# Transposing probabilities and normalised rows by DMA instead of on TensorE, in a fused attention and feed-forward kernel

### What does this kernel compute?

```python
qkv = x @ W_qkv.T + b_qkv
q, k, v = jnp.split(qkv, 3, axis=-1)
q = q * scaling                      # 16 heads of 64, blocks of 64 tokens
attn = softmax(einsum('bhnld,bhnmd->bhnlm', qb, kb), axis=-1)
out = einsum('bhnlm,bhnmd->bhnld', attn, vb)
x = layernorm(x + (out @ W_out.T + b_out))
gate = einsum('bsd,hd->bsh', x, wg); up = einsum('bsd,hd->bsh', x, wu)
h = silu(gate) * up                  # hidden 3072
x = layernorm(x + einsum('bsh,dh->bsd', h, wd))
```

### What does the change do?

Both transposes leave TensorE and ScalarE. SyncE issues a DMA with `transpose=True` from SBUF to SBUF for each unit of probabilities (256 KB) and each group of 128 normalised rows (256 KB), in the same queue as the reloads and write-backs of weight tiles. `pT` has two buffers, and the attend matmuls wait for the DMA's semaphore, as do the first gate/up tile of a stage, and VectorE before it writes `pm` or `x1b` again. The write-back of a tile is issued when the loop over tiles is three tiles further. The scores no longer wait for x1's transposes to leave `ps_s`.

```diff
-        pT = sb("pT", 1024)
+        pT = sb("pT", 2 * 1024)
@@ SyncE
-            for tile in TILES:
+            def transpose_x1(a):
+                if a > 0:
+                    sq.wait_ge(p_u, MCH * a)
+                for l in range(4):
+                    g = 4 * a + l
+                    sq.wait_ge(v_nb, g + 1)
+                    sq.dma_start(out=x1T[:].rearrange("p (k j) -> p k j", j=512)[:, :, l * 128:(l + 1) * 128],
+                                 in_=x1b[:, (g % 2) * E:(g % 2 + 1) * E], transpose=True).then_inc(d_xt[g % 2], 16)
+
+            def transpose_p(a, c):
+                n = NU * a + c
+                o = (n % 2) * 1024
+                if n >= 2:
+                    sq.wait_ge(p_o, n - 1)
+                sq.wait_ge(v_p, 2 * n + 2)
+                sq.dma_start(out=pT[:, o:o + 1024].rearrange("p (q m) -> p q m", m=128),
+                             in_=pm[:, o:o + 1024], transpose=True).then_inc(d_pt[n % 2], 16)
+
+            for c in range(NU):
+                transpose_p(0, c)
...
+            for i, tile in enumerate(TILES):
+
+                before = TILES[i - RING] if i >= RING else None
+                step = before if before and before[0] == "gu" else None
+                if step and step[2] == 0:
+                    transpose_x1(step[1])
+                if i >= 3 and is_kept(TILES[i - 3]):
+                    keep(TILES[i - 3])
+                if not is_cast(tile):
+                    load(tile)
+                c = unit_at(soft_slot, step[2]) if step else None
+                if c is not None and step[1] + 1 < NS:
+                    transpose_p(step[1] + 1, c)
@@ TensorE
             def scores(a, c):
                 n = NU * a + c
-                if c > 0:
+                if n > 0:
                     tn.wait_ge(v_sub, 2 * n)
-                elif a > 0:
-                    tn.wait_ge(a_xt, 4 * a)
...
-            def transposes(a, c):
+            def attend(a, c):
                 n = NU * a + c
+                o = (n % 2) * 1024
                 if n > 0:
                     tn.wait_ge(a_o, n)
-                tn.wait_ge(v_p, 2 * n + 2)
-                for q in range(8):
-                    o = (n % 2) * 1024 + q * 128
-                    i = tn.transpose(ps_t[:].bitcast(BF16)[:, q * 128:(q + 1) * 128],
-                                     pm[:, o:o + 128], ident[:])
-                i.then_inc(p_t, 1)
-
-            def attend(a, c):
-                n = NU * a + c
-                tn.wait_ge(a_t, n + 1)
+                tn.wait_ge(d_pt[n % 2], 16 * (n // 2 + 1))
...
-            def x1_transposes(a, l):
...
             def gate_up(s, j):
                 if j == 0:
-                    tn.wait_ge(a_xt, 4 * (s + 1))
+                    for i in range(2):
+                        tn.wait_ge(d_xt[i], 16 * 2 * (s + 1))
@@ ScalarE
-            def transposed(a, c):
...
-            def x1_transposed(a, l):
...
@@ VectorE
                 if n >= 2:
-                    v.wait_ge(p_t, n - 1)
+                    v.wait_ge(d_pt[n % 2], 16 * (n // 2))
...
                 if g >= 2:
-                    v.wait_ge(p_xt, g - 1)
+                    v.wait_ge(d_xt[b], 16 * (g // 2))
```

More of the change, by code:

```diff
@@ L41, in soft_slot @@
     return 2 * c + 5
-def t_slot(c):
-    return 2 * c + 6
 def o_slot(c):
@@ L182, in build_nc @@
         d_x = [sem("d_x%d" % i) for i in range(4)]
+        d_xt = [sem("d_xt%d" % i) for i in range(2)]
+        d_pt = [sem("d_pt%d" % i) for i in range(2)]
         d_y = [sem("d_y%d" % i) for i in range(4)]
@@ L186, in build_nc @@
         d_keep = [sem("d_keep%d" % i) for i in range(RING)]
[L188 to L192, removed]
+        p_v, p_q, p_k, p_s, p_o = (sem("p_" + n) for n in ("v", "q", "k", "s", "o"))
+        p_w, p_g, p_u, p_d = (sem("p_" + n) for n in ("w", "g", "u", "d"))
+        a_v, a_q, a_k, a_e, a_o = (sem("a_" + n) for n in ("v", "q", "k", "e", "o"))
+        a_th = sem("a_th")
         v_init, v_max, v_sub, v_sum, v_rc, v_p = (sem("v_" + n) for n in ("init", "max", "sub", "sum", "rc", "p"))
@@ new lines, in transpose_p, with keep @@
+            def transpose_p(a, c):
[8 more added lines that the diff above has]
+                transpose_p(0, c)
+            def keep(tile):
+                kept = wqk_s if tile[0] == "qk" else wgu_s
+                sq.wait_ge(d_cast[slot(tile)], LANDED[tile])
+                sq.dma_start(out=kept[tile[2]], in_=ring_of(tile)).then_inc(d_keep[slot(tile)], 16)
@@ L242, in _, with load @@
+            def load(tile):
                 kind, s, c = tile
-                kept = wqk_s if kind == "qk" else wgu_s
                 at = keep_at(kind, c)
[L245 to L253, removed]
+                if s == at + 1:
+                    first = (kind, at, c)
+                    sq.wait_ge(d_keep[slot(first)], KEPT[first])
+                wait_slot_free(sq, tile)
+                sq.dma_start(out=ring_of(tile),
+                             in_=(wqk_s if kind == "qk" else wgu_s)[c]).then_inc(d_load[slot(tile)], 16)
@@ L474, in attend @@
                                       vt[:, l * E + h * 64:l * E + (h + 1) * 64],
-                                      pT[:, (r * 4 + l) * 128:(r * 4 + l + 1) * 128],
+                                      pT[:, o + (r * 4 + l) * 128:o + (r * 4 + l + 1) * 128],
                                       start=True, stop=True)
@@ L560, in attention @@
                     scores(a, c)
-                c = unit_at(t_slot, j)
-                if c is not None:
-                    transposes(a, c)
                 if j >= 22:
@@ L577, in _ @@
                 queries_keys(0, c)
-                transposes(0, c - 2)
                 scores(0, c)
@@ L581, in _ @@
             for c in range(NU - 2, NU):
-                transposes(0, c)
                 attend(0, c)
@@ L587, in _ @@
                 values(1, l)
-            for l in range(4):
-                x1_transposes(0, l)
             for s in range(NS):
@@ L599, in _ @@
                 down(s, 0)
-                if more:
-                    x1_transposes(a, 0)
                 down(s, 1)
@@ L604, in _ @@
                     project(a, 2)
-                    x1_transposes(a, 1)
                 down(s, 2)
@@ L608, in _ @@
                     project(a, 3)
-                    x1_transposes(a, 2)
                 down(s, 3)
-                if more:
-                    x1_transposes(a, 3)
         @block.scalar
@@ L687, in attention @@
                     queries_keys(a, c)
-                c = unit_at(t_slot, j)
-                if c is not None:
-                    transposed(a, c)
             ac.wait_ge(d_const, 16 * 3)
@@ L703, in _ @@
                 queries_keys(0, c)
-                transposed(0, c - 2)
                 attended(0, c - 2)
@@ L707, in _ @@
             for c in range(NU - 2, NU):
-                transposed(0, c)
                 attended(0, c)
@@ L711, in _ @@
                 values(1, l)
-            for l in range(4):
-                x1_transposed(0, l)
             for s in range(NS):
@@ L721, in _ @@
                         attention(a, j)
-                if a < NS:
-                    for l in range(4):
-                        x1_transposed(a, l)
         @block.vector
```

### Where does the old version spend its time?

One profiled execution on the slowest core, in us unless ns is written; L12 is line 12 of the kernel. 1 busy time (PEld: TensorE's weight loads), 2 busy tenths in 40 slices (PEclk: granted clock), 3 DMA queues, 4 the chain that ended last, 5 costly groups with the idle time before them and its releaser, 6 DMA issues.

```text
span 1642.0 us, 24085 instructions; the slowest of 8 cores (1619.3 to 1642.0 us)
## 1 busy us (share of the span) xinstructions
PE 1573.6 (96%) x8448; PEld 724.7 (44%) x8448; DVE 838.5 (51%) x1314; ACT 422.2 (26%) x609; POOL 217.2 (13%) x317
## 2 busy tenths in 40 slices
PE   4869999999799999999999999999999999999997
PEld 1434444444344444444444444444444444444443
DVE  1662566526555267543664446643665536644433
ACT  1412342023330233202440134302342024411110
POOL 2040113211202001022001210022000220002001
PEclk9867899999999999999999999999999999999999
DMA  9782799339933375414451243513444144312411
GB/s 156 140 139 42 145 172 190 109 81 212 231 87 122 89 211 162 116 52 143 141 156 64 89 143 129 154 52 104 143 137 119 52 141 141 129 65 83 150 63 52
DMA packets 57124, 201.35 MB, mean 123 GB/s; under 512 B 6192, under 2 KB 10288, under 8 KB 55984
## 3 DMA queue, kind: packets, MB, share of 16 engines
q0 software_dynamic: 25472, 85.99, 26.2%
q1 hardware_dynamic: 31536, 113.83, 20.7%
HBM read 218.67 MB, written 33.55 MB: 154 GB/s over the span
## 4 chain that ended last, share of the span: by engine, by line
PE 90%; DMA 6%; issue 1%; DVE 1%; ACT 1%; POOL 0%; POOLq 0%; SPq 0%; DVEq 0%; ACTq 0%
PE ps_f L529 39%; PE ps_f L545 20%; PE ps_a L433 12%; PE ps_a L413 7%; PE ps_a L487 7%; DMA ring<-wqk 3%; PE ps_t L463 2%; DMA wv_s<-wv 2%; DMA wqk_s<-ring 1%; PE ps_t L473 1%; PE ps_s L450 1%; PE ps_s L502 1%; DMA ring<-wgu_s 1%; DVE pm L760 0%; ACT pT L649 0%
## 5 line engine op out<-in xcount | busy, mean ns | idle before, releaser
L529 PE MATMUL ps_f<-x1T,ring 128*128 128x512 bf16 x3072 | 702.1, 384 | 12.3 <-DMA ring<-wgu_s 6.1
L529 PEld LDWEIGHTS ps_f<-x1T,ring 128*128 128x128 bf16 x3072 | 298.7, 99 | 368.9 <-issue 43.7
L545 PE MATMUL ps_f<-wd_s,hT 128*128 128x512 bf16 x1536 | 336.2, 379 | 1.0 <-DVE hT L780 1.0
L770 DVE SCALAR_TENSOR_TENSOR th<-th,ps_f 128x512 f32<-128x512 f32 x192 | 132.0, 687 | 394.3 <-ACT th L675 392.3
L545 PEld LDWEIGHTS ps_f<-wd_s,hT 128*128 128x128 bf16 x1536 | 149.4, 98 | 177.5 <-issue 1.5
L675 ACT ACTIVATE th<-ps_f 128x512 f32<-128x512 f32 x192 | 114.7, 597 | 307.3 <-PE ps_f L529 307.3
L433 PE MATMUL ps_a<-xT_s,ring 128*128 128x512 bf16 x768 | 173.9, 379 | 0.5 <-DMA ring<-wqk 0.4
L780 DVE TENSOR_TENSOR hT<-th,ps_f 128x512 bf16<-128x512 f32 x192 | 131.9, 687 | 61.5 <-PE ps_f L529 58.2
L827 DVE SCALAR_TENSOR_TENSOR x<-ps_f,x 128x512 f32<-128x512 f32 x64 | 44.2, 691 | 190.2 <-PE ps_f L545 190.2
L664 ACT ACTIVATE x1T<-ps_s 128x1024 bf16<-128x1024 bf16 x32 | 32.5, 1024 | 361.4 <-PE ps_s L502 361.2
L413 PE MATMUL ps_a<-wv_s,xT_s 128*128 128x512 bf16 x512 | 120.6, 393 | 4.6 <-DMA wv_s<-wv 4.6
(11 more groups left out here) (44 smaller groups left out, 811.0 us busy)
## 6 DMA issues: line engine op xcount, KB each, us to landing
ring<-wgu_s SPq DMA_DIRECT2D x144, 512.0 KB, 3.9
ring<-wgu POOLq DMA_DIRECT2D x48, 512.0 KB, 8.5
ring<-wqk_s SPq DMA_DIRECT2D x40, 512.0 KB, 3.6
x<-x POOLq DMA_DIRECT2D x32, 512.0 KB, 7.2
y<-x POOLq DMA_DIRECT2D x32, 512.0 KB, 3.1
wgu_s<-ring SPq DMA_DIRECT2D x24, 512.0 KB, 8.8
xT_s<-xT POOLq DMA_DIRECT2D x8, 1024.0 KB, 11.0
wd_s<-wd POOLq DMA_DIRECT2D x12, 512.0 KB, 11.0
```

The source lines that it names most:

```text
L529: i = tn.matmul(ps_f[:, b:b + 512], w[:, wi * 1024 + k * 128:wi * 1024 + (k + 1) * 128], x1T[:, k * 512:(k + 1) * 512], start=(k == 0), st ...
L545: i = tn.matmul(ps_f[:, b:b + 512], hT[:, m * 512 + l * 128:m * 512 + (l + 1) * 128], wd[:, m * E + half * 512:m * E + (half + 1) * 512], ...
L770: v.scalar_tensor_tensor(t, t, 1.0, ps_f[:, b:b + 512], ALU.add, ALU.mult).then_inc(v_st, 1)
```

### How fast was the old version?

| | before |
|---|---|
| time, median of 3 | 1630.31 us (1629.07 to 1631.14) |
| time of the profiled execution | 1643.69 us, span 1642.0 us (core 5) |
| TensorE busy | 1573.6 us, 96% |
| VectorE busy | 838.5 us, 51% |
| ScalarE busy | 422.2 us, 26% |
| mean granted TensorE clock, cores | 0.971 to 0.989 |
| chain that ended last | TensorE 90%, DMA 6%, other 4% |

### Faster or slower?

Run time went up by 3.4%.

The changed kernel takes 1687.7 us (median; 1679.68 to 1690.84) against 1630.43 us before: ratio 1.0345, 95% interval [1.0305, 1.0385]. It is 57 us slower; 1591 us was predicted, with a range of 1573 to 1650. In some executions of a kernel the cores of a die ran longer at a lower granted clock, and those are left out of every time and ratio from here on. The profiled execution took 1679.68 us, span 1677.9 us (core 4).

The account below looks back on a forecast made before the run. The prediction took TensorE, busy 96% of the span, to bound the kernel. From 1630 us it took 44 us for the removed groups and added 5 us for late transposes, giving 1591 us, range 1573 to 1650.

Parts of the forecast that it names:

- The gain on TensorE: On TensorE, removing 96 transpose groups at 0.46 us each was to save 44 us.
- Hidden in steady stages: Before the attend matmuls of steady stages, a 7.0 us window was to hide the transposing DMA entirely.
- The estimate of 4 to 6 us for a landing: Each 256 KB transposing DMA on SyncE's queue was to land in 4 to 6 us, judged from plain transfers.
- one landing for all stages: The same 4 to 6 us landing everywhere: hidden in stages, 5 us in all in the attention before the first.
- its way to the other side: Transposes landing after 8.8 us, 1.8 beyond the window in 64 units: 115 us more, 1701 us; slower had chance 0.26.
- such a wait would move to the attend matmuls: TensorE's idle time before the transpose groups, 11.0 + 1.1 us waiting for VectorE, moves to the attend matmuls; none counted.

### Why was the prediction wrong?

**What costs the time.** The main cause is that the DMAs that transpose the probabilities land late while GpSimd's queue loads and casts weights: 14.4 us (median of eight) in the attention ahead of the first stage and 15.2 us in the first stage, against 3.3 us in a late, quiet one. TensorE's own work between the probabilities and the attend matmuls hides 7.0 us of a landing in a stage, and next to nothing for the last two units ahead of the first stage. TensorE waits 114.9 us for these DMAs on the profiled core, 91.7 of it before 345 us. That outweighs all that TensorE saves: some 43 us of transposes (96 groups at 0.44 to 0.45 us), and 22 us that it had waited in the kernel before (core 7) for the probabilities and for ScalarE's copies of them. These terms make about 50 of the 58.6 us between the two cores; the rest isn't shown term by term. With the first 16 units of 64 put back on TensorE, the ratio to the kernel before went from 1.0345 to 0.9878; with none of the probabilities on DMA and only the normalised rows, to 0.9782.

**The gain on TensorE: right.** The prediction took 0.46 us off for each of 96 groups, 44 us. In steady stages the distance from one down projection to the next fell from 192.0 to 186.7 us at best, 5.3 us for 12 groups, and 1.8 us for the four of x1 alone, 0.44 to 0.45 us a group.

**Hidden in steady stages: right.** The estimate of 4 to 6 us for a landing was high there: 3.3 us at the median in a late stage, 3.0 at the least. The attend matmuls of late stages hardly wait, 9.2 us in all from 640 us on.

**The failed step: one landing for all stages.** The prediction set the first stage's cost at nothing and that of the attention ahead of it at 5 us. In the profiled pair they cost 36.3 and 20.0 us, and against a core of the kernel before with a higher granted clock (0.989) 48.1 and 24.2 us. The write-backs of weight tiles, at 8.8 us with twice the bytes, and the DMA slices at nine tenths were in the trace of before. The prediction used the 8.8 us only for its way to the other side, in which they would strike all 64 units alike and give 1701 us; the measured 1687.7 us are near that by luck, since most of the waits fell on the first 16 of the 64 units. The 8.8 us should have priced the stages in which loads run, where the transpose is later still. Seven waits make up the 91.7 us; the longest is 36.0 us. The last units of the first attention are the worst: nothing else is left for TensorE, and GpSimd issues nine loads of 512 KB and one of 1 MB just there. Of the 36.0 us about 10 are VectorE's write of the probabilities, slow beside GpSimd's bias additions; the kernel before had waited for that too (9.46 us on core 7), as the prediction had said that such a wait would move to the attend matmuls. Then the transpose took 25.7 us to land. With GpSimd's loads and additions held back until the transposes had landed, the last two units waited 3.9 and 5.7 us.

**Why so late.** The packets of all queues ran on the core's 16 DMA engines. Between 94 and 131 us GpSimd's loads kept them 91.7% busy with 1440 packets of some 4 KB, and two transposes of 0.26 MB each made nearly all of the 2053 packets of SyncE's queue, 256 bytes apiece. Copying the same 256 KB plainly, with 912 packets fewer a unit, landed after 8.9 us in the first stage instead of 15.2, and cut TensorE's waits from 114.9 to 49.3 us (from 101.8 to 114.9 down to 41.6 to 55.0 over the cores); the time came to 0.9874 of before. So about half of the waits or more belong to the transposing transfer and the others to any small one. That packets of the two queues take turns one for one fits the counts while GpSimd's queue kept the engines over 97% busy: 469 packets of it beside 470 of SyncE's between 40 and 50 us, and 750 beside 749 between 111.4 and 127 us. At the second pace a transpose's 1056 packets would take some 22 us, an estimate from these counts, and the worst one landed after 25.7. Where the loads thinned out the transposes went ahead, 559 beside 1244 between 213 and 224 us. No run tested the turns by themselves. The Trainium skill (DMA: Bandwidth & Descriptors, "Issuing engines are not separate DMA queues") says that transfers of all issuing engines run on the same 16 DMA engines and interleave; the runs agree. The Trainium skill (Advanced Engine Details and Errata, "X-Bar Transpose (TRN2)") says that "TRN2 transpose DMAs are as fast as regular DMAs". For the landing of 256 KB the runs don't agree: by little in quiet stretches, 3.0 us at the least against 2.3 us for the plain copy, and by much beside the loads, 15.2 against 8.9 us.

**SyncE's queue and the late write-backs: not the main cause.** In the two early attentions every one of the 16 transposes was issued within 0.1 us of VectorE's write, so none stood behind anything in SyncE's program. The waits of 36.0 us at 131 us and of 13.7 us at 224 us come before the first write-back is issued at 254.7 us. Those of 16.0 us at 288 us and 17.4 us at 327 us come after it, and what write-backs in flight add to them wasn't separated. With loads added to a late stage that has no write-backs, the landing went from 3.3 to 18.4 us. The kernel with the new queue and late write-backs but the probabilities on TensorE took 0.9782 of the time before.

**What a wait costs on top.** Behind a long wait TensorE was slower for a while: the 16 queries/keys matmuls behind the wait of 13.7 us in the first stage took 5.85 us, and 3.63 where no wait stood before them. The mean granted clock of the first stage was 0.88 (164 to 344 us), against 0.99 on core 7 of before and 0.90 on its core 5, which had no such waits; so a low clock isn't by itself a sign of waits.

### What carries over to other kernels?

Work that leaves the busiest engine for the DMA queues has to be priced stage by stage, by what lands at that time beside the other queues' traffic, and set against the slack of that stage; a landing from a quiet stage says nothing of a loading one. Start with the transfer that has slack: x1's transposes gave the whole gain at 3.1 us to landing, while those of the probabilities gave theirs only in quiet stages (186.7 us a stage instead of 190.2). If both are wanted, keep TensorE's path for all stages in which weights still stream in. Keeping it for the first 16 units alone gave 1624.33 us, and for all 64, with x1's transposes on DMA, 1603.82; no kernel between the two was run. Or issue the loads behind the transposes, and look at what they then hit instead.

### What did the runs show of the hardware beyond that?

- A transposing DMA of 256 KB from SBUF to SBUF occupied SyncE's queue for 1.24 us at the median, where the plain copy took 0.47 us. Beside the loads it occupied the queue for up to 16.1 us, so whatever stands behind it there is held as well.
- VectorE's two writes of `pm`, 1.41 us together as a rule, took 10.80 us while GpSimd added the bias to four tiles (94.50 to 103.73 us), and 10.66 us in the kernel before. With those additions held back until `pm` was written, its writes averaged 763 ns instead of 837. A wait for a DMA that is issued behind such a write has this delay in it.
- x1's transposes landed after 3.0 us at the median in the changed kernel, but up to 22.4 us where loads held back until then fell on them. So they too are late when they land beside loads.
